# Moving VectorE's side jobs to the end of each expert pass, and spreading the last block's normalisation and routing

### What is the reference?

```python
def reference(x, ...):
    x = x + attention(layernorm(x), Wq, bq, Wk, Wv, bv, Wo, bo)     # chunked mask, 16 heads
    return x + ffn(layernorm(x), gate_w, w1, b1, w2, b2)

def ffn(x, gate_w, w1, b1, w2, b2):                                 # E = 8, F = 512, TOP_K = 2
    probs = softmax(einsum('bsd,ed->bse', x, gate_w))
    topk_probs, topk_idx = top_k(probs, 2)
    h = gelu(w1[topk_idx] x + b1[topk_idx])
    y = w2[topk_idx] h + b2[topk_idx]
    return sum(y * topk_probs[..., None], axis=-2)
```

### What was edited?

Within a step of the expert stage after its first, VectorE does the side jobs after the two `h_lo` operations instead of before them. The last block's side jobs, which took steps 2, 2, 3, 3, 4, 5, 6, 8, 9, 11, 12, 14 and 15 of the stage, take steps 3, 4, 5, 6, 7, 8, 9, 11, 12, 14, 15, 16 and 17.

```diff
@@ -128,7 +128,7 @@
     else:
-        _when = (N_STEPS + k for k in (2, 2, 3, 3, 4, 5, 6, 8, 9, 11, 12, 14, 15))
+        _when = (N_STEPS + k for k in (3, 4, 5, 6, 7, 8, 9, 11, 12, 14, 15, 16, 17))
     for _n, _what in zip(_when, (*NORM_PARTS * ("normalise",), "project", "norm_2", "norm_2x", "x2_turn", "logits", "route",
                                  "gates", "gates_turn", "b2_add")):
         at_step(_n, _what, _j)
@@ -880,8 +880,9 @@
-                for what, a in sorted(SIDE.get(n, ()), key=lambda w: (w[0] == "o_copy") == (n < N_STEPS)):
-                    side(what, a)
+                if n <= N_STEPS:
+                    for what, a in sorted(SIDE.get(n, ()), key=lambda w: (w[0] == "o_copy") == (n < N_STEPS)):
+                        side(what, a)
                 m = n - N_STEPS
                 if 0 <= m < N_EXPERT:
 
@@ -890,6 +891,9 @@
                         fs = slice(2 * half, 2 * half + 2)
                         nc.vector.tensor_tensor(h_lo[:, m % 2, fs, :], h_sb[:, m % 2, fs, :],
                                                 h_hi[:, m % 2, fs, :].bitcast(F32), ALU.subtract).then_inc(h_low, 1)
+                if n > N_STEPS:
+                    for what, a in SIDE.get(n, ()):
+                        side(what, a)
```

### What does the profiler show before the change?

The page is one execution under the profiler, slowest core; times in us unless marked ns, Lnnn a source line. Parts: engine busy times, 40 slices in busy tenths (PEclk is TensorE's granted clock), DMA queues, the critical chain, the costliest instruction groups (busy, mean ns, idle before and its releaser), DMA issues.

```text
span 544.4 us, 8942 instructions
## 1 busy us (share of the span) xinstructions
PE 488.4 (90%) x3410; PEld 253.7 (47%) x3410; DVE 318.7 (59%) x702; ACT 447.4 (82%) x554; POOL 55.1 (10%) x56
## 2 busy tenths in 40 slices
PE   1966879789999998989999999999999899999995
PEld 1865222222313232221213212467788788888884
DVE  6796583775635555323423032389976776666665
ACT  1468779789898898999999999985788778787873
POOL 4110000210000006000003200491000000000000
PEclk9997799999999999999999999998999999999999
DMA  6501011000000100000000300011112111111210
GB/s 191 174 20 61 2 20 20 7 8 10 10 11 11 58 12 1 13 10 3 8 4 8 61 6 7 0 30 39 45 54 59 39 52 44 63 57 41 68 48 19
DMA packets 17740, 18.98 MB, mean 35 GB/s; under 512 B 2256, under 2 KB 11392, under 8 KB 17568
## 3 DMA queue, kind: packets, MB, share of 16 engines
q1 hardware_dynamic: 17696, 18.39, 12.3%
HBM read 15.17 MB, written 1.11 MB: 30 GB/s over the span
## 4 chain that ended last, share of the span: by engine, by line
PE 43%; ACT 22%; issue 9%; DVE 6%; POOL 3%; SPq 1%; DMA 0%; ACTq 0%; DVEq 0%
ACT probs L507 19%; PE pv L1108 14%; PE ring L1091 13%; PE pv L1070 8%; PE ring L1053 4%; POOL w_parts L435 2%; DVE probs L866 2%; PE misc L897 2%; ACT h_sb L519 1%; POOL w_parts L433 1%; ACT h_hi L524 1%; SPq L357 1%; PE misc L1008 1%; PE misc L987 1%; PE misc L997 1%
## 5 line engine op out<-in xcount | busy, mean ns | idle before, releaser
L507 ACT ACTIVATE probs<-ring 128x1024 f32<-128x1024 f32 (+10 forms) x316 | 270.3, 1011 | 24.9 <-PE ring L1053 24.3
L1070 PE MATMUL pv<-probs,v_op 128*32 128x512 f32 (+11 forms) x1376 | 160.2, 538 | 9.5 <-DVE probs L866 9.1
L1053 PE MATMUL ring<-q_op,k_op 64*128 64x512 bf16 (+11 forms) x688 | 107.3, 350 | 14.6 <-ACT probs L507 7.1
L519 ACT ACTIVATE h_sb<-ring,b1T 128x512 f32<-128x512 f32 x128 | 80.9, 684 | 36.1 <-PE ring L1091 30.7
L891 DVE TENSOR_TENSOR h_lo<-h_sb,h_hi 128x1024 fp32r<-128x1024 f32 x64 | 80.0, 1257 | 38.5 <-ACT h_hi L524 38.5
L866 DVE TENSOR_TENSOR probs<-probs,mask 128x400 f32<-128x400 f32 (+11 forms) x76 | 48.2, 659 | 86.5 <-ACT probs L507 86.2
L1053 PEld LDWEIGHTS ring<-q_op,k_op 64*128 64x128 bf16 x688 | 27.2, 93 | 144.5 <-ACT probs L507 122.6
L1091 PE MATMUL ring<-x_parts,w_parts 128*128 128x512 f32 x384 | 92.6, 390 | 0.0
L1108 PE MATMUL pv<-h_hi,w_parts 128*128 128x512 f32 x248 | 84.9, 404 | 4.6 <-issue 3.1
L1091 PEld LDWEIGHTS ring<-x_parts,w_parts 128*128 128x128 f32 x384 | 71.9, 188 | 15.9 <-issue 1.0
L524 ACT CAST h_hi<-h_sb 128x1024 fp32r<-128x1024 f32 x64 | 67.2, 1050 | 2.0
(11 more groups left out here) (128 smaller groups left out, 332.9 us busy)
## 6 DMA issues: line engine op xcount, KB each, us to landing
gb<-gates_dram SPq DMA_DIRECT2D x32, 256.0 KB, 3.1
raw<-in_L_ffn_w_dram SPq DMA_DIRECT2D x16, 256.0 KB, 2.9
sums<-o_sb SPq DMA_DIRECT2D x128, 16.0 KB
x_sb<-_attn_hidden_states_dram SPq DMA_DIRECT2D x4, 256.0 KB, 4.2
limrow<-limit_dram SPq DMA_DIRECT2D x1, 1024.0 KB, 9.7
out_dram<-x_sb SPq DMA_DIRECT2D x4, 256.0 KB, 2.4
wqkv<-in_L_attn_Wq_dram SPq DMA_DIRECT2D x1, 64.0 KB, 3.7
wqkv<-in_L_attn_Wk_dram SPq DMA_DIRECT2D x1, 64.0 KB, 3.4
```

What stands on the lines that cost most here:

```text
L507: nc.scalar.activation(to, of, ACT.Exp).then_inc(ring_drained, 1)
L519: ins = nc.scalar.activation(h_sb[:, m % 2, f, :], ring[:, s % 3, k, :], ACT.Gelu_apprx_tanh, bias=b1T[:, FT * (m % E) + f:FT * (m % E) + ...
L1053: ins = nc.tensor.matmul(to, k_op[rows, 2 * g + c, P * kt:P * kt + P], q_op[rows, u % 2, c, c0:QB], start=True, stop=True, tile_position=( ...
L1070: ins = nc.tensor.matmul(pv[32 * k:32 * k + 32, c0:QB], v_op[:, kt, col:col + 32], probs[:, n % 3, k, c0:QB], start=(kt == 0), stop=(kt == ...
```

### How long did it take before?

| what | value |
|---|---|
| median of 3 runs | 544.75 us (544.64 to 545.77) |
| profiled execution, its time and its span | 546.19 us, 544.4 us |
| mean granted TensorE clock | 0.983 of full speed |
| busy share of the span: PE, ACT, DVE, POOL | 90%, 82%, 59%, 10% |
| expert stage: first L1091 matmul, last matmul | 348.05 us, 540.21 us |
| one h_lo (L891), mean of 64 | 1.257 us |
| one 128-column reciprocal of a normalisation part (L794), and its multiply (L795) | 0.95 us, 0.29 us |
| the two operations of an input split (L852, L853) | 0.43 us, 0.69 us |
| copies and adds of 128x512 among the side jobs (L800, L809, L847, L856) | 0.67 to 0.69 us |
| table loads of ScalarE around the last block's routing (L493, L519) | 1.28 us each |

### What did the forecast say?

VectorE's read of the single accumulator, which TensorE's second matmuls await, bounds the expert stage. Waits of 10.7 us against 4.5 to 5, with the clock cancelling, were put at some 5.3 us slower: 550.0 us, range 546.3 to 553.5.

### What happened to the run time?

New time over old: 1.0175, so slower.

The changed kernel takes 554.38 us (median of 4 runs, 554.05 to 555.79) against 545.04 us for the kernel before in the same comparison: a ratio of 1.0175, 95% interval 1.0153 to 1.0196. It is 9.3 us slower. The profiled execution's span went from 544.4 to 554.0 us.

What follows compares the result with a forecast made beforehand.

Steps and rivals of the forecast that it cites:

- What bounds the stage: Expert stage: TensorE's second matmuls await VectorE's accumulator read, with 0.2 us of slack; each job before it delays TensorE.
- The new waits: TensorE's waits in the expert stage after the change: 10.7 us in all, against 4.5 to 5 before.
- The statistics with the input split: Second norm's statistics, 3.8 us, sharing a pass with the 1.1 us input split: a 4.5 us wait of TensorE.
- the routing: Routing and gates behind h_lo, ScalarE's table loads no longer overlapped: a 3.5 us wait of TensorE.
- The normalisation parts: Four side jobs of 1.2 us behind h_lo, of which two pay: 2.2 us of TensorE waits.
- The copies and adds: Side jobs of 0.7 us behind h_lo: some 0.5 us together, as side jobs' matmuls cover part.
- What spreading gives: Spreading the last block's side jobs over other passes removes the 2 us wait of TensorE and its slow clock.
- The clock: One long wait probably costs TensorE's clock again, about the 1.6 us that went, so that cancels.
- The sum: Expert-stage waits of 10.7 us against 4.5 to 5, clock cancelling: net some 5.3 us slower.
- The way to the other side: Small jobs stay hidden once TensorE has waited; statistics and routing stop it 2 to 3 us; near 541 us; faster: 0.09.

### Why was the prediction right about the direction and wrong about the size?

The change made the kernel 9.3 us slower (545.04 to 554.38 us); the prediction was 5.3 us, 550.0 us with an upper end of 553.5. The main cause of the outcome is the order within a pass: with the spreading kept and only the order put back, the kernel took 546.60 us, so the order costs 7.8 us. With the order changed alone, in the old passes, it took 557.73 us.

- **What bounds the stage: right.** The prediction said that the read of the single accumulator has 0.2 us of slack in a quiet pass, so that a job put between `h_lo` and the read stops TensorE. In the changed kernel TensorE waits 11.3 us for such reads instead of 4.5, and the chain of waits goes from `h_lo` through the jobs and the read to the second layer. Ahead of `h_lo` VectorE idles for ScalarE (0.95 us at 382.88 us, for one): with the jobs put back there and the new passes kept, the waits were 4.9 us.
- **The new waits: nearly right.** Predicted 10.7 us against 4.5 to 5; measured 11.3 against 4.5. The statistics with the input split made TensorE wait 4.67 us (predicted 4.5), the routing 3.70 (3.5): VectorE idled 2.73 us for ScalarE, which loaded two tables, and did 1.9 us of routing only behind `h_lo`. The normalisation parts cost 2.7 us (2.2), with every other pass paying; this size is in part luck, as the longer of these two waits, 1.66 us, also holds slow operations of VectorE during GpSimd's last work, which the prediction did not count. The copies and adds cost no wait that the profile shows (predicted 0.5). With statistics and routing alone put back ahead of `h_lo`, the kernel took 548.19 us, and the waits were 7.4 us.
- **What spreading gives: right for the wait that it named, but no gain.** The 2.05 us wait and its slow clock went, as said. With the spreading alone, though, the same pair came back where the statistics now share a pass with the input split: the wait there was 2.04 us and the clock 0.64, and the kernel took 546.60 us, 0.25% slower than before (interval 0.11 to 0.39%).
- **The clock: the step that failed.** The prediction let one long wait cost the clock again, "about the 1.6 us that went, so that cancels", and so put the clock at nothing in its sum. Two waits cost it. After waits of 4.67 and 3.70 us the granted clock was 0.54 and 0.66, and twelve matmuls took 5.02 and 4.17 us instead of about 2.85, with another 0.3 us in the first layer behind the second: some 3.8 us, against 1.6 us before. Extra matmuls run in those two waits, with the first read as late as ever, brought the second layers back to 2.87 and 2.90 us at a clock of 1.00 and the kernel to 551.86 us, 2.5 us less; the stage in the trace was 3.8 us shorter. So by the traces about 2.2 us of the missing 4 are this term; by the timed 2.5 us less the 1.6 us of before it would be 0.9.
- **The sum: too low for its own terms.** Waits of 10.7 us in place of 4.5 to 5 are 5.7 to 6.2 us more, and with the clock cancelled that is the loss; the prediction wrote 5.3. The waits measured 6.8 us more. With 2.2 us for the clock that makes 9.0 of the 9.3 us; what is left was not taken apart.

The Trainium skill's page "TensorE: Matmul & The Clock Gate", in "Part 1: The HAM clock gate", says that the clock passed to the array is set by how busy it has been. The run with matmuls in the waits agrees: 0.54 and 0.66 became 1.00.

The way to the other side, small jobs that stay hidden after TensorE has waited once, did not happen: with the statistics and the routing ahead of `h_lo` and only the small jobs behind it, the kernel was still 1.6 us slower than with all jobs ahead (548.19 against 546.60 us), and in that comparison the slow stretch was absent from the slower kernel.

### What carries over to other kernels?

VectorE did its work here in program order, so its idle time belonged to a place in that order: a side job is hidden where the engine waits for somebody else's data, up to the length of that wait, and can cost nearly its full length just ahead of an operation that others wait for (4.8 us of jobs made a wait of 4.67 us), even if the engine is only 59% busy. When the waits of TensorE are summed, each wait that is about to grow needs a second term for the clock behind it, and the terms do not cancel by default. Spreading jobs over more passes moved a wait here instead of removing it, since one of the new passes already held another job.

### What was not expected of the hardware?

Whether the clock fell did not follow from the length of the last wait alone. It was low after waits of 2.05 us (before) and 2.04 us (spreading alone), 3.66 and 4.08 us (the new order in the old passes), 3.70 and 4.67 us (the changed kernel), and it stayed full after 2.66 us (statistics and routing put back ahead of `h_lo`) and 3.09 us (the new order in the old passes).

Each of these is one execution, and executions of one kernel differ. With the spreading alone ten runs took 545.10 to 547.46 us at mean granted clocks from 0.987 (the fastest) to 0.981 (the four slowest). In the attention stage, which no edit here touches, the clock from 90 to 110 us was 1.00 in the traces of the kernel before and of the changed one, and 0.91 in all the others. So a wait that kept the clock in one trace is not shown to keep it in every execution.

Nor do the matmuls always start slow: after the 2.04 us wait with the spreading alone the starts (from 403.34 us on) are first 0.34 and 0.24 us apart; 404.51 to 404.94 is 0.43 us, 1.2 us after TensorE had resumed (timeline of that kernel, the lines behind that wait).

```profile
403.68 0.40 PE L1108 MATMUL pv<-h_lo,w_parts 128*128 128x512 f32 x1
403.92 0.80 PE L1108 MATMUL pv<-h_hi,w_parts 128*128 128x512 f32 x2
404.51 0.63 PE L1108 MATMUL pv<-h_lo,w_parts 128*128 128x512 f32 x1
404.94 1.05 PE L1108 MATMUL pv<-h_hi,w_parts 128*128 128x512 f32 x2
```
